# A windowed attention rebuilt on 32x32 array tiles, with its overlapping parts added on chip

## The edit

- `turned_rows` gets 960 columns ahead of its images and holds half of each normalised value; weights of queries and keys are doubled in their place.
- Scores: queries are masked for two heads in each group of 32 partitions, not for eight, and one product for each block and pair of heads takes a 32x32 tile of weights: 128 products an image, each 30 columns. The scores fill 128 partitions.
- Values: the weights are a window's 32 keys by 32 features (a pair of heads), 40 columns move (2 heads, 20 queries): 128 products an image. The result stands transposed, so head masks on VectorE, the turning back and the sum over heads are gone.
- The output projection uses `wo` with the rows of one head of each pair set to zero (`wo0`, `wo1`), four products of 320 columns an image, its result transposed. VectorE adds it with the inputs of the windows into `turned_rows` itself, the later window's part into the next block's columns.
- Nothing is stored to DRAM between the stages. `combine_windows` turns `turned_rows` back by 320 products with the identity, ScalarE scales h, VectorE adds them and takes statistics.

```diff
...
+PAD = 960
+NTC = PAD + B * L + 2 * WP
...
+        PT = [bank[:, 2 + u, 0:2 * P].rearrange("p (a h x) -> p a h x", a=2, x=16) for u in range(2)]
+        V = [bank[:, 2 + u, 2 * P:3 * P] for u in range(2)]
+        AT = bank[:, 4:8, 0:GW * 4 * HOP].rearrange("p w (s q) -> p w s q", q=HOP)
+        Y = [bank[:, n, 0:NB * HOP] for n in range(2)]
...
-                for j in range(first, first + nb // 2):
-                    at = 3 * HOP * (j - j0)
-                    width = min(8 * HOP, 512 - at)
-                    last = pe.matmul(bank[0:Q8, n, at:at + width], qm[u][:, j, :, :],
-                                     kx[u][:, HOP * j:HOP * j + width], start=True, stop=True)
...
+            def score(b, u, n):
+
+                for j in range(SB):
+                    for r in range(PAIRS):
+                        own = slice(WP * r, WP * (r + 1))
+                        at = HOP * (n * SB + j)
+                        last = pe.matmul(bank[own, n, 3 * HOP * j:3 * HOP * (j + 1)], qm[u][own, n * SB + j, :, :],
+                                         kx[u][own, at:at + 3 * HOP], start=True, stop=True)
+                last.then_inc(scored, 1)
...
+                pe.transpose(PT[n % 2][:, 0, :, :], pr[u][:, 0, GW * n + 1:GW * n + 5, :], c["ident"][:, :])
+                pe.transpose(PT[n % 2][:, 1, :, :], pr[u][:, 1, GW * n:GW * n + 4, :], c["ident"][:, :])
                 pe.wait_ge(spread, b + 1)
...
+                pe.matmul(V[n % 2], xw[u][:, GW * n:GW * (n + 1), :], wv[:, :], start=True, stop=True).then_inc(turned, 1)
+
+            def attend(n):
+                for r in range(PAIRS):
+                    for w in range(GW):
+                        keys = slice(WP * w, WP * (w + 1))
+                        last = pe.matmul(bank[WP * r:WP * (r + 1), 4 + w, 4 * HOP * (n % GW):4 * HOP * (n % GW + 1)],
+                                         vb[n % 2][keys, WP * r:WP * (r + 1)], pt[n % 2][keys, 2 * r:2 * r + 2, :, :],
+                                         start=True, stop=True)
+                last.then_inc(attended, 1)
+
+            def project_out(b):
+                pe.wait_ge(o_in, 2 * (b + 1))
+                if exists(b + 2):
+                    pe.wait_ge(k_in, b + 3)
+                    pe.wait_ge(q_in, b + 3)
...
+                for n in range(2):
+                    for par, w in enumerate((wo0, wo1)):
+                        of = o[:, :, :, 2 * par + 1 - n, :, :].rearrange("p f k w q -> p (f k) (w q)")
+                        last = pe.matmul(Y[n], w[:, :], of, start=(par == 0), stop=(par == 1))
+                    last.then_inc(y_ps, 1)
+
+            def one(b, u):
                 for n in range(NGR):
...
+                    pe.wait_ge(turned_in, 2 * (NGR * b + n + 1))
+                    if n == 0:
+                        wait_for(pe, o_in, 2 * b)
+                    if n == GW:
+                        pe.wait_ge(o_in, 2 * b + 1)
+                    ahead = (b, u, n + 2) if n + 2 < NGR else (b + 1, 1 - u, n + 2 - NGR)
+                    if n == 2 and exists(b + 1):
+                        score_waits(b + 1)
+                    if exists(ahead[0]):
                         turn(*ahead)
...
+                    if n in (2, 3) and exists(b + 1):
+                        score(b + 1, 1 - u, n - 2)
+                    attend(n)
+                    if n == 0 and exists(b - 1):
+                        project_out(b - 1)
+                if exists(b + 2):
+                    project(b + 2)
...
+                act.activation(pt[n % 2][:, :, :, :].rearrange("p h a q -> p a h q"), PT[n % 2][:, :, :, 0:HOP],
+                               ACT.Copy).then_inc(turned_in, 1)
+                act.activation(vb[n % 2][:, :], V[n % 2], ACT.Copy).then_inc(turned_in, 1)
+
+            def heads(b, f):
+                act.wait_ge(attended, NGR * b + GW * (f + 1))
+                wait_for(act, y_ps, 2 * b)
+                act.activation(o[:, f, :, :, :, :].rearrange("p k s w q -> p w (k s) q"), AT, ACT.Copy).then_inc(o_in, 1)
...
+            def finish(b):
+
+                dve.wait_ge(y_ps, 2 * (b + 1))
+                dve.wait_ge(both_in, b + 1)
+                dve.scalar_tensor_tensor(out=turned_rows[:, bass.ds(b * OWN, OWN)], in0=Y[0][:, 0:OWN],
+                                         scalar=bias[:, 0:1], in1=both[:, :], op0=ALU.add, op1=ALU.add).then_inc(z_in, 1)
+                dve.tensor_tensor(turned_rows[:, bass.ds(b * OWN + AHEAD, OWN)], Y[1][:, 0:OWN],
+                                  turned_rows[:, bass.ds(PAD + b * L + HOP, OWN)], ALU.add).then_inc(z_in, 1)
...
+        @block.sync
+        def _(sp):
+            for k in range(PARTS):
+                sp.dma_start(h[:, k * q * E:(k + 1) * q * E].rearrange("p (t e) -> p t e", e=E),
+                             h_keep[k * q * P:(k + 1) * q * P, :].rearrange("(t p) e -> p t e", p=P))\
+                  .then_inc(landed[k], 16)
...
+            for g in range(NG):
+                wait_for(pe, added, g - NK + 1)
+                for t in range(W):
+                    for odd in range(2):
+                        l = 2 * (W * g + t) + odd
+                        at = l // HOP * HOP * B + l % HOP
+                        last = pe.matmul(ps[g % NK][B * odd:B * (odd + 1), t * E:(t + 1) * E],
+                                         turned_rows[:, at:at + HOP * (B - 1) + 1:HOP], c["ident"][:, :],
+                                         start=True, stop=True)
+                last.then_inc(turned, 1)
...
```

More of the change, by code:

```diff
@@ L1215, in window_attention @@
         qs = s.sb("qs", [P, NB * HOP])
-        qm = [s.sb(f"qm{u}", [P, NB, NH, HOP]) for u in range(2)]
+        qm = [s.sb(f"qm{u}", [P, NB, 2, 16]) for u in range(2)]
         bm = s.sb("bm", [P, NB, 3])
@@ L1230, in window_attention @@
-        OT, Y = bank[:, 6, 0:GW * Q8].rearrange("p (w k) -> p w k", w=GW), bank[:, 7, 0:E]
-        const_in, cleared = s.sem("const_in"), s.sem("cleared")
+        pt = [s.sb(f"pt{u}", [P, NH, 2, HOP]) for u in range(2)]
+        vb = [s.sb(f"vb{u}", [P, E]) for u in range(2)]
+        o = s.sb("o", [P, 2, GW, 4, GW, HOP])
+        both = s.sb("both", [P, OWN])
+        bank = s.ps("bank", [P, 8, 512])
+        PT = [bank[:, 2 + u, 0:2 * P].rearrange("p (a h x) -> p a h x", a=2, x=16) for u in range(2)]
@@ L1236, in window_attention @@
         summed, inverted, weighted = s.sem("summed"), s.sem("inverted"), s.sem("weighted")
-        bv_in, bias_ps, bias_in, biased = s.sem("bv_in"), s.sem("bias_ps"), s.sem("bias_in"), s.sem("biased")
-        om_in, ot_ps, ot_in, y_ps, y_in = (s.sem(n) for n in ("om_in", "ot_ps", "ot_in", "y_ps", "y_in"))
-        stored = [s.sem(f"stored{u}") for u in range(2)]
+        turned, turned_in, attended, o_in = (s.sem(n) for n in ("turned", "turned_in", "attended", "o_in"))
+        y_ps, both_in, z_in, edges = s.sem("y_ps"), s.sem("both_in"), s.sem("z_in"), s.sem("edges")
@@ L1240, in window_attention @@
         block = s.block()
-        NCLEAR = 8
-        banks = [(n, n * SB, min(SB, NB - n * SB)) for n in range(NS)]
+        NCLEAR = 6
         def images(eng, one):
-            one(0, 0, 0, True, False)
-            one(1, 1, 0, False, False)
+            one(0, 0)
+            one(1, 1)
             with eng.Fori(1, B // 2 - 1) as i:
                 for u in range(2):
-                    one(2 * i + u, u, i, False, False)
-            one(B - 2, 0, B // 2 - 1, False, False)
-            one(B - 1, 1, B // 2 - 1, False, True)
+                    one(2 * i + u, u)
+            one(B - 2, 0)
+            one(B - 1, 1)
@@ L1255, in _, with exists, image @@
+        def exists(b):
+            return not isinstance(b, int) or 0 <= b < B
+        def image(b):
+            return turned_rows[:, bass.ds(PAD + b * L, L)]
         @block.sync
@@ L1259, in _ @@
             sp.dma_start(cols[:, :], c["at1_cols"]).then_inc(const_in, 16)
[L1260 to L1273, removed]
         @block.gpsimd
         def _(pool):
[L1277 to L1282, removed]
             def mask(b, u):
@@ L1287, in mask @@
                 wait_for(pool, scored, NS * (b - 1))
-                heads = cols[:, 3:3 + NH].unsqueeze(1).unsqueeze(3).broadcast_to([P, NB, NH, HOP])
-                of = qs[:, :].rearrange("p (j q) -> p j q", q=HOP).unsqueeze(2).broadcast_to([P, NB, NH, HOP])
-                pool.tensor_tensor(qm[u][:, :, :, :], of, heads, ALU.mult).then_inc(masked, 1)
+                pairs = cols[:, 3:5].unsqueeze(1).unsqueeze(3).broadcast_to([P, NB, 2, HOP])
+                of = qs[:, :].rearrange("p (j q) -> p j q", q=HOP).unsqueeze(2).broadcast_to([P, NB, 2, HOP])
@@ new lines, in mask, with spread_rows, add_rows_before @@
+                pool.tensor_tensor(qm[u][:, :, :, 0:HOP], of, pairs, ALU.mult).then_inc(masked, 1)
+            def spread_rows(b, u):
+                wait_for(pool, turned, NGR * (b - 1))
+                cols_ = turned_rows[:, bass.ds(PAD + b * L, NB * HOP + WP - HOP)]
```

(257 more changed lines are left out.)

172 lines of the change are left out of this document (56 added, 116 removed).

## The program it belongs to

```python
# x = layernorm(h): 64 images, 324 tokens, 128 features; 8 heads of 16
starts = np.arange(0, L - 20 + 1, 10)              # 31 windows of 20 tokens, one every 10
idx = starts[:, None] + np.arange(20)
normed = layernorm(x[:, idx]) * ln_g + ln_b
segs_out = normed + mha(normed, w_in, b_in, w_out, b_out)     # inside each window
out = jnp.zeros_like(x).at[:, idx.reshape(-1)].add(vals)      # vals: segs_out by image
cnt = jnp.zeros((B, L)).at[:, idx.reshape(-1)].add(1.0)
return out / jnp.clip(cnt, 1.0)[..., None] + x     # and h + this, outside
```

## Where the time went without the edit

| | before |
|---|---|
| median of 3 runs | 5007.88 us (4998.01 to 5008.04) |
| profiled execution | 5005.17 us, span 5003.3 us |
| TensorE (PE) busy | 3404.0 us, 68% |
| weight loads (PEld) busy | 2909.4 us, 58% |
| VectorE (DVE) busy | 3002.9 us, 60% |
| ScalarE (ACT) busy | 1841.2 us, 37% |
| GpSimd (POOL) busy | 2073.8 us, 41% |

### Profiler output for the unedited kernel

One profiled execution on the slowest core, in us unless ns is written; L12 is line 12 of the kernel. 1 busy time (PEld: TensorE's weight loads), 2 busy tenths in 40 slices (PEclk: granted clock), 3 DMA queues, 4 the chain that ended last, 5 costly groups with the idle time before them and its releaser, 6 DMA issues. The chain is left out here.

```text
span 5003.3 us, 95731 instructions
## 1 busy us (share of the span) xinstructions
PE 3404.0 (68%) x28153; PEld 2909.4 (58%) x28153; DVE 3002.9 (60%) x7222; ACT 1841.2 (37%) x5556; POOL 2073.8 (41%) x1664
## 2 busy tenths in 40 slices
PE   8677777760099638999999999992052216565554
PEld 8566666660099627888888888881042215444443
DVE  3677777766444486666666666665665799811110
ACT  0244444430044245666656656661020016511111
POOL 0244444405756403444444444442100005488887
PEclk9899999985599859999999999996585556687887
DMA  9300000002122240000000000008633000033333
GB/s 302 144 0 0 0 0 0 0 1 75 53 69 70 82 133 16 20 24 20 20 24 20 20 24 20 20 24 168 172 90 40 0 0 0 10 60 60 57 60 45
DMA packets 351225, 243.75 MB, mean 49 GB/s; under 512 B 74785, under 2 KB 326305, under 8 KB 349761
## 3 DMA queue, kind: packets, MB, share of 16 engines
q1 hardware_dynamic: 256208, 171.13, 12.3%
q0 software_dynamic: 50752, 46.50, 4.7%
q10 hardware_dynamic: 44208, 25.43, 2.1%
HBM read 130.72 MB, written 112.17 MB: 49 GB/s over the span
## 5 line engine op out<-in xcount | busy, mean ns | idle before, releaser
L1446 ACT ACTIVATE at_vb<-at_bank 32x128 f32<-32x128 f32 x2048 | 543.3, 265 | 39.3 <-PE at_bank L1364 0.6
L1372 PE MATMUL at_bank<-at_vb,at_pt 128*80 128x256 f32 x2048 | 528.0, 380 | 0.0
L1297 POOL TENSOR_TENSOR at_pr<-at_pr,at_inv 80x640 f32<-80x640 f32 x128 | 162.4, 1269 | 794.8 <-DVE at_inv L1528 794.8
L1538 DVE TENSOR_TENSOR at_om<-at_bank,at_cols 80x256 f32<-80x256 f32 x1024 | 400.7, 411 | 99.8 <-PE at_bank L1372 96.8
L1546 DVE TENSOR_REDUCE at_ot<-at_bank 128x80 f32<-128x320 f32 x512 | 249.9, 488 | 293.9 <-PE at_bank L1380 293.9
L1346 PEld LDWEIGHTS at_bank<-at_kx,at_qm 128*80 128x80 f32 x4096 | 335.7, 153 | 39.5 <-POOL at_qm L1290 6.3
L2206 PE MATMUL ffn_up<-ffn_xt,ffn_wu 128*128 128x324 f32 (+1 forms) x384 | 192.6, 662 | 240.1 <-DVE ffn_xt L2264 191.6
L2274 DVE TENSOR_TENSOR ffn_y<-ffn_yps,ffn_x 108x384 f32<-108x384 f32 x64 | 35.7, 558 | 527.2 <-DMA out_dram<-ffn_y,ffn_at 518.6
L1346 PE MATMUL at_bank<-at_kx,at_qm 128*80 128x80 f32 (+1 forms) x4096 | 334.9, 235 | 5.4 <-POOL at_qm L1290 5.4
L2175 POOL DMA_INDIRECT out_dram<-ffn_y,ffn_at x192 | 304.8, 1588 | 63.4 <-issue 58.0
L1372 PEld LDWEIGHTS at_bank<-at_vb,at_pt 128*80 128x80 f32 x2048 | 284.9, 151 | 67.6 <-issue 0.3
(11 more groups left out here) (285 smaller groups left out, 9373.0 us busy)
## 6 DMA issues: line engine op xcount, KB each, us to landing
tok_x<-in_patches_dram SPq DMA_DIRECT2D x98, 384.0 KB, 3.8
window_rows<-at_y SPq DMA_DIRECT2D x64, 448.0 KB, 3.1
sorted_rows<-wide_turned_rows SPq DMA_DIRECT2D x11, 1056.0 KB, 14.3
ffn_x<-sorted_rows SPq DMA_DIRECT2D x88, 132.0 KB, 2.1
add_y<-token_out SPq DMA_DIRECT2D x18, 576.0 KB, 4.2
h_keep<-front_h SPq DMA_DIRECT2D x6, 1728.0 KB, 15.2
out_dram<-back_h ACTq DMA_DIRECT2D x6, 1728.0 KB, 16.0
expert_rows<-lg_xn SPq DMA_DIRECT2D x54, 192.0 KB, 2.1
```

The source lines that it names most:

```text
L1372: pe.matmul(AV[0:Q8, t, :, :], pt[n % 2][:, t, :, :, :], vb[n % 2][:, t, :, :], start=True, stop=True).then_inc(av_ps, 1)
L1446: act.activation(vb[n % 2][rows, :, w, :], V[rows, :].rearrange("p (t k) -> p t k", t=2), ACT.Copy).then_inc(vb_in, 1)
L1538: dve.tensor_tensor(om[0:Q8, :, VC * t:VC * (t + 1)].rearrange("p w (g d) -> p w g d", g=HH), AV[0:Q8, t, :, :].rearrange("p w (g d) -> p ...
```

## A guess before measuring

TensorE was taken to bound the second attention; 18.3 us of work plus 1.5 us of waits an image saves 243 us, combining 100 us. Predicted 4665 us, between 4510 and 4880 us.

## Measured

| | before | after |
|---|---|---|
| median | 5004.68 us (4 runs) | 4846.0 us (4 runs, 4841.94 to 4850.03) |
| span of the profiled execution | 5003.3 us | 4848.0 us |
| second attention, first key product to last output product | 1521.1 us | 1466.3 us |
| from there to the first work of the next stage | 189.6 us | 87.0 us |
| instruction packets on q8 | 28 | 369 |

The account below looks back on a forecast made before the run.

Parts of the forecast that it names:

- 243 us from the attention: Second attention: an image falls from 23.58 to 19.8 us, so the stage gains 64 x 3.8 = 243 us.
- TensorE is the bound before, and an image takes 23.58 us: Second attention before the change: TensorE busy for 48.50 of 50 us, one image following another after 23.58 us.
- The 256 small products cost about 40 ns each: Second attention: 128 score and 128 value-weighting products on 32x32 tiles, estimated at 40 ns each, 10.2 us an image.
- the rival, that small tiles cost the full 70 ns and make the kernel slower: Second attention: 70 ns a tile, 27.5 us an image, kernel about 5160 us; chance of slower 0.13.
- 18.3 us of work on TensorE an image: Second attention: 8.1 us of kept or new full-size work plus 10.2 us of small products an image.
- About 1.5 us of new waits an image: Second attention: scores, softmax and weighting have only some groups of time before the next image's transposes; about 1.5 us.
- Combining takes 90 us instead of 190: Combining after the attention: 320 products at 0.265 us take 85 us, other work beside them; gain 100 us.

## Looking back

### Why the prediction was right in direction and wrong in size

The forecast was 4665 us, 343 us less than before, of which 243 us from the attention and 100 us from the combining. Measured were 4846.0 us: 54.8 us from the attention and 102.6 us from the combining.

**The main cause of the measured outcome** is that the change made TensorE's loop so long that its instructions were read again by DMA in every round, which ate most of what the smaller products gave. The loop of two images grew from 784 to 2,224 weight loads and matmuls; instruction packets rose from 28 to 369 in the execution. Two kernels, both with one buffer each in place of two for the operands that this takes, differ in nothing but TensorE's loop: with one image in it (1,112 weight loads and matmuls, 45 packets) the kernel took 4521.1 us, with two (369 packets) 4859.8 us. That is 338.7 us, 5.3 us for each of 64 images, where the attention's gain in the changed kernel was 54.8 us in all. In the changed kernel TensorE stood still for 3.6 us an image with nothing to wait for, and at a mean granted clock of 0.76 in place of 1.00 the rest ran slower.

- *TensorE is the bound before, and an image takes 23.58 us.* Right: in the middle of the stage (2300 to 2800 us) it was busy for 491.51 of 500 us before and for 365.99 after.
- *The 256 small products cost about 40 ns each.* Mis-sized, on the safe side: 126 recorded passes of score products, 63 products, took 1.25 us, 20 ns each. The 70 ns from which the 40 were estimated came from products with 128 weight columns and 64 moving ones; the rival, that small tiles cost the full 70 ns and make the kernel slower, fell.
- *18.3 us of work on TensorE an image.* It was busy for 365.99 / 22 = 16.6 us, and for 14.6 us in the kernel with one image in the loop.
- *About 1.5 us of new waits an image.* This is the step that failed. TensorE idles for (500 - 365.99) / 22 = 6.1 us an image. The waits for other engines are (41.3 + 13.4) / 22 = 2.5 us of that, 1 us more than forecast, and ScalarE's copies end them. The other 3.6 us is instruction reading, for which the sum had no term: it counted products and their time, and not how many instructions the loop body holds.
- *Clock.* The sum had no term for it, since the granted clock of the attention before was 1.00. After gaps of 1.75 and 1.90 us TensorE worked at 1.2 GHz (0.50), where the same 32 passes took 0.44 us and not 0.35 us; over the 500 us the mean was 0.76. The idle time was paid for a second time there.
- *Combining takes 90 us instead of 190, because 320 products at 0.265 us take 85 us and the rest runs beside them.* The number is right, 87.0 us instead of 189.6 us, but by luck: the products took 49.85 us of TensorE, 0.156 us each, and did not set the pace. The first scaling of h ended a wait of 12.95 us for its load; from then on VectorE's 40 additions of window results to h followed each other every 1.54 us (3364.9 to 3425.0 us), and the last statistics filled the rest. In each of these steps VectorE adds for 0.69 us and takes statistics for 0.86 us, which is all of the 1.54 us. ScalarE's four scalings take as long (101 in 39.01 us), and TensorE waits for VectorE:

```profile
3363.23 39.01 ACT L1592 ACTIVATE back_h<-back_h,comb_drop,comb_keep 128x128 f32<-128x128 f32 x101 [12.95 <-DMA back_h<-h_keep]
```

```profile
3398.81 0.69 DVE L1611 TENSOR_TENSOR back_h<-comb_z,back_h 128x512 f32<-128x512 f32 x1
3399.41 0.86 DVE L1605 BATCH_NORM_STATS2 all_stats<-back_h 128x6 f32<-128x128 f32 x4
3400.34 0.69 DVE L1611 TENSOR_TENSOR back_h<-comb_z,back_h 128x512 f32<-128x512 f32 x1
```

```profile
3399.55 1.21 PE L1581 MATMUL comb_z<-all_ident,wide_turned_rows 128*64 128x128 f32 x16 [0.34 <-DVE back_h L1611]
```

Where the loop held one image and nothing was read again, the kernel took 4521.1 us, so without that reading the forecast of 4665 us would have been too cautious.

The Trainium skill bears on this in "Advanced Engine Details and Errata", section ISA Cache: it gives 128 KB of instruction cache on TensorE and lines of 16 KB for 256 instructions. By that section of the Trainium skill, as an estimate, 2,224 instructions are 139 KB and do not fit, 1,112 and 784 do. The traces agree: only the loop of 2,224 was read again, in packets of 6.05 MB / 369 = 16.4 KB. Where between 1,112 and 2,224 the limit lies no run here shows.

### What to carry to other kernels

Splitting a product into many small tiles multiplies instructions, so count what a loop body holds on each engine before and after, and look at the instruction queue's packets on the profile's page: when they rise with the rounds of a loop, idle time marked "issue" in the middle of equal instructions is the price. Fixed buffers that let a body hold one round instead of two can be worth more than the double buffering that they replace (4521.1 us here, against 4846.0 us). A gap on TensorE is paid twice when the granted clock falls after it.

### What the runs showed of the hardware that was not expected

- Products of 32x32 weights and 30 columns, over the four tiles on the diagonal, ran at 1.25 us / 63 = 20 ns each (126 recorded passes), two passes and two weight loads. In "TensorEngine Tiling (Array Packing)", section Instruction Overhead, the Trainium skill gives about 60 cycles for each matmul. At 2.4 GHz that is 25 ns, an estimate by that section of the Trainium skill; in a stream over four tiles the traces show 1.25 us / 126 = 9.9 ns a pass, so there it is not paid one after the other.
- The loop that did not stay was read again in every round: with two images in it 6.05 MB of instructions came in place of 0.74 MB with one, 5.31 MB over the 30 rounds of the loop, 0.18 MB or about 11 packets a round.
- The stops did not come where the loop jumps back alone: one of 1.75 us came after 57 passes of one run of scores, in the middle of straight code. Of the 11 packets of a round only four came with a stop, of 1.0 to 2.5 us each between 2440 and 2535 us; with the others it did not stop in this way.
